# By-key attention stage: image context as one block-diagonal matmul, the matmuls of a step in another order

**Trace summary.** The page is one execution under the profiler, slowest core; times in us unless marked ns, Lnnn a source line. Parts: engine busy times, 40 slices in busy tenths (PEclk is TensorE's granted clock), DMA queues, the critical chain, the costliest instruction groups (busy, mean ns, idle before and its releaser), DMA issues.

```text
span 839.5 us, 18328 instructions
## 1 busy us (share of the span) xinstructions
PE 793.3 (94%) x7156; PEld 667.7 (80%) x7156; DVE 506.4 (60%) x1537; ACT 299.7 (36%) x705; POOL 124.2 (15%) x174
## 2 busy tenths in 40 slices
PE   4559899999999999999999999999999999999998
PEld 2336799859987699868998599877998689976988
DVE  6564745677375863858456763758637684656533
ACT  3504452154422453144421453134531445215330
POOL 2230120211111120211202111202202102001000
PEclk8658999999999999999999999999999999999999
DMA  7920031110401022000301004000220004000000
GB/s 227 252 82 24 2 95 48 30 34 5 141 15 28 26 60 82 21 23 24 116 27 42 21 13 134 20 23 25 75 68 22 3 25 134 8 5 20 5 1 23
DMA packets 36785, 42.53 MB, mean 51 GB/s; under 512 B 9335, under 2 KB 33815, under 8 KB 36509
## 3 DMA queue, kind: packets, MB, share of 16 engines
q1 hardware_dynamic: 35163, 38.21, 15.5%
q0 software_dynamic: 1536, 3.15, 1.3%
HBM read 13.47 MB, written 4.27 MB: 21 GB/s over the span
## 4 chain that ended last, share of the span: by engine, by line
PE 83%; DVE 9%; issue 3%; DMA 1%; ACT 1%; POOL 1%; SPq 1%; ACTq 0%; DVEq 0%; POOLq 0%
PE ps L863 40%; PE ps L1006 20%; PE ps L916 7%; PE ps L919 4%; PE ps L946 4%; PE ps L942 3%; PE ps L957 2%; DVE xn L594 2%; PE ps L869 2%; PE ps L907 1%; PE ps L875 1%; DVE x1t L604 1%; SPq L278 1%; DVE mx L626 1%; DVE hid L704 1%
## 5 line engine op out<-in xcount | busy, mean ns | idle before, releaser
L863 PE MATMUL ps<-x2t,w_hi 128*128 128x320 f32 (+2 forms) x1200 | 302.3, 316 | 0.9 <-DVE x2t L604 0.9
L863 PE MATMUL ps<-x2t,w_lo 128*128 128x320 f32 (+2 forms) x800 | 240.7, 310 | 0.0
L863 PEld LDWEIGHTS ps<-x2t,w_hi 128*128 128x128 f32 (+1 forms) x1200 | 202.3, 185 | 5.2 <-issue 1.4
L1006 PE MATMUL ps<-w_down,hid 128*128 128x192 f32 x960 | 189.9, 338 | 3.3 <-DVE h L714 2.0
L704 DVE TENSOR_TENSOR hid<-sg,ps 128x320 f32<-128x320 f32 x192 | 93.5, 487 | 145.0 <-PE ps L863 122.8
L1006 PEld LDWEIGHTS ps<-w_down,hid 128*128 128x128 f32 x960 | 152.9, 189 | 14.6 <-DVE h L714 2.3
L863 PEld LDWEIGHTS ps<-x2t,w_lo 128*128 128x128 f32 (+1 forms) x800 | 147.9, 185 | 2.4
L476 ACT ACTIVATE sg<-ps 128x320 f32<-128x320 f32 x192 | 83.5, 435 | 126.8 <-PE ps L863 125.1
L458 ACT ACTIVATE hid<-ps 128x612 f32<-128x612 f32 x96 | 65.4, 681 | 107.7 <-PE ps L919 107.7
L626 DVE TENSOR_REDUCE mx<-ps 128x4 f32<-128x612 f32 x96 | 75.9, 790 | 11.0 <-PE ps L919 8.0
L719 DVE SCALAR_TENSOR_TENSOR h<-ps,rt,h 128x192 f32<-128x192 f32 x120 | 50.0, 417 | 52.7 <-PE ps L1006 48.3
(11 more groups left out here) (112 smaller groups left out, 980.7 us busy)
## 6 DMA issues: line engine op xcount, KB each, us to landing
q_stack<-qk_parts SPq DMA_DIRECT2D x48, 160.0 KB, 3.0
k_stack<-qk_parts SPq DMA_DIRECT2D x48, 160.0 KB, 3.0
q_stack<-qk_parts SPq DMA_DIRECT2D x48, 80.0 KB, 2.4
k_stack<-qk_parts SPq DMA_DIRECT2D x48, 80.0 KB, 2.1
hid<-in_w_split SPq DMA_DIRECT2D x8, 458.0 KB, 8.1
patches<-in_patches SPq DMA_DIRECT2D x8, 384.0 KB, 3.0
out<-h SPq DMA_DIRECT2D x8, 384.0 KB
w_down<-in_w_down SPq DMA_DIRECT2D x1, 1152.0 KB, 14.0
```

The source lines that it names most:

```text
L863: ins = mm(out, l, r, start=(i == 0), stop=(i == 4))
L1006: ins = mm(ps[:, bank, 0:D], hid[:, CH * e + c, P * t:P * (t + 1)], w_down[:, CH * e + c], start=(c == 0), stop=(c == CH - 1))
```

**Starting point.**

| what | value |
|---|---|
| median of three runs | 843.8 us |
| profiled execution, its span | 841.34 us, 839.5 us |
| TensorE / VectorE / ScalarE busy | 793.3 / 506.4 / 299.7 us |
| by-key stage of the fourth group, 362.26 to 384.00 us | 21.74 us |
| busy there: TensorE / VectorE / ScalarE | 21.74 / 15.98 / 11.11 us |
| image context matmuls, 768 passes (two for each fp32 matmul) | 44.4 us |
| text exponentials, 96 of 128x612 | mean 0.681 us |

**Computes.**

```python
h = jnp.concatenate([tok_ref(x), txt_ref(x_txt)], axis=1)      # 25 image + 128 text positions
q, k, v = split_heads(n @ Wq.T + bq), ...                      # n = layernorm(h)
scores = jnp.einsum('bhid,bhjd->bhij', q, k) / 4 + chebyshev_bias
probs = jax.nn.softmax(scores, axis=-1)
ctx = jnp.einsum('bhij,bhjd->bhid', probs, v)
h = h + ctx
h = h + ffn(layernorm(h))          # a shared expert and three routed ones, gate/up/down
```

**Change tried.** The image values become a block-diagonal 128x128 matrix (four heads, 32 rows by 32 columns each, zeros elsewhere), so that one matmul over all 128 partitions replaces four of 32x32. VectorE fills it with four copies of 32 partitions instead of one copy. The image scores leave the bank of the text scores for columns 153 to 305 of the bank that takes the context; they therefore wait until the context of two steps before has been copied out of it. Text and image exponentials wait for their own scores. In iteration s TensorE runs text scores (s), a down unit if there is one, the transposes that stood at the end of iteration s-1, image context (s-1), image scores (s), text context (s-1). A down unit moves from step 9 to step 10.

```diff
-        v_img = sb("v_img", [P, NB, QUADS, 32])
+        v_img = sb("v_img", [P, NB, QUADS, P])
...
-        SLOT = [1, 3, 5, 9]
+        SLOT = [1, 3, 5, 10]
...
+            def exps_txt(g, s):
                 bank = 3 * (s % 2)
-                s2_done.wait(act, g, s + 1)
+                s2_txt.wait(act, g, s + 1)
                 if s >= 2:
                     pv_done.wait(act, g, s - 1)
                 nc.scalar.activation(prob_t[s % 2].rearrange("p (k h) c -> p k (h c)", k=2),
-                                     ps[:, bank:bank + 2, 0:2 * S], ACT.Exp, scale=0.25)
+                                     ps[:, bank:bank + 2, 0:2 * S], ACT.Exp, scale=0.25).then_inc(exp_txt.handle, 1)
+
+            def exps_img(g, s):
+                s2_img.wait(act, g, s + 1)
+                nc.scalar.activation(prob_i[s % 2], ps[:, PV_BANK[s % 2], S:2 * S], ACT.Exp, scale=0.25
+                                     ).then_inc(exp_img.handle, 1)
...
+                for s in range(NB * QUADS + 2):
                     if s < NB * QUADS:
-                        exps(g, s)
+                        exps_txt(g, s)
-                    for what, t in among(s):
+                    for what, t in among(s - 1):
                         if what == "x2":
                             high_x(g, t, x2t_done, x2_high, x2t, X2_BANK[t])
+                    if s < NB * QUADS:
+                        exps_img(g, s)
...
+                for i in range(4):
+                    q = slice(32 * i, 32 * i + 32)
+                    v.tensor_copy(v_img[q, :, :, 32 * i:32 * i + HD],
+                                  ps[q, 7, 0:D].rearrange("p (b t d) -> p b t d", b=NB, d=HD)
+                                  ).then_inc(v_img_done.handle, 1)
...
+            def txt_by_key(g, s):
                 if s % QUADS == 0:
                     nm_in[s // QUADS].wait(pe, g)
                 if s >= 2:
-                    exp_done.wait(pe, g, s - 1)
+                    exp_txt.wait(pe, g, s - 1)
+                scores_txt(*by_key(s), 3 * (s % 2)).then_inc(s2_txt.handle, 1)
+
+            def img_by_key(g, s):
                 if s >= 2:
                     pv_copied.wait(pe, g, s - 1)
+                scores_img(*by_key(s), PV_BANK[s % 2], S).then_inc(s2_img.handle, 1)
+
+            def context_img(g, s):
+                exp_img.wait(pe, g, s + 1)
+                mm(ps[:, PV_BANK[s % 2], 0:S], v_img[:, s // QUADS, s % QUADS], prob_i[s % 2], start=True, stop=False)
+
+            def context_txt(g, s):
+                b, t = s // QUADS, s % QUADS
+                exp_txt.wait(pe, g, s + 1)
                 for i in range(4):
+                    ins = mm(ps[32 * i:32 * i + 32, PV_BANK[s % 2], 0:S], v_txt[:, b, 4 * t + i], prob_t[s % 2][:, i],
+                             start=False, stop=True)
                 ins.then_inc(pv_done.handle, 1)
...
-                    if s:
-                        context(g, s - 1)
-                    for what, i in among(s):
+                    for what, i in among(s - 1):
                         event(what, i)
+                    if 0 < s <= NB * QUADS:
+                        context_img(g, s - 1)
+                    if s < NB * QUADS:
+                        img_by_key(g, s)
+                    if 0 < s <= NB * QUADS:
+                        context_txt(g, s - 1)
```

More of the change, by code:

```diff
@@ L158, in build @@
         v_mm, v_all_done, v_txt_done = count("v_mm", NB + 1), count("v_all_done", 1), count("v_txt_done", NB)
-        v_img_mm, v_img_done = count("v_img_mm", 1), count("v_img_done", 1)
+        v_img_mm, v_img_done = count("v_img_mm", 1), count("v_img_done", 4)
         s1_done, max_done = count("s1_done", NB * QUADS), count("max_done", NB * QUADS)
@@ L162, in build @@
         nm_in = [count(f"nm_in{b}", 16) for b in range(NB)]
-        s2_done, exp_done, pv_done, pv_copied = (count(n, NB * QUADS) for n in ("s2_done", "exp_done", "pv_done", "pv_copied"))
+        s2_txt, s2_img, exp_txt, exp_img, pv_done, pv_copied = (
+            count(n, NB * QUADS) for n in ("s2_txt", "s2_img", "exp_txt", "exp_img", "pv_done", "pv_copied"))
         ct_done, ct_recip, ct_norm, added = count("ct_done", T), count("ct_recip", T), count("ct_norm", T), count("added", T)
@@ L270, in exchange @@
             def exchange(n):
-                s2_done.wait(sp, n, 0)
+                s2_img.wait(sp, n, 0)
                 pass_waits(sp)
@@ L451, in mid_qk @@
                 nc.scalar.activation(qk_part(i, 1), qk_rest_of(i), ACT.Copy).then_inc(qk_mid.handle, 1)
-            def exps(g, s):
+            def exps_txt(g, s):
                 bank = 3 * (s % 2)
-                s2_done.wait(act, g, s + 1)
+                s2_txt.wait(act, g, s + 1)
                 if s >= 2:
@@ L458, in exps @@
                 nc.scalar.activation(prob_t[s % 2].rearrange("p (k h) c -> p k (h c)", k=2),
-                                     ps[:, bank:bank + 2, 0:2 * S], ACT.Exp, scale=0.25)
-                nc.scalar.activation(prob_i[s % 2], ps[:, bank, 2 * S:3 * S], ACT.Exp, scale=0.25
-                                     ).then_inc(exp_done.handle, 1)
+                                     ps[:, bank:bank + 2, 0:2 * S], ACT.Exp, scale=0.25).then_inc(exp_txt.handle, 1)
[3 more added lines that the diff above has]
+                                     ).then_inc(exp_img.handle, 1)
             def copy_logits(g):
@@ L523, in group @@
                     act.wait_ge(w_split, 8)
-                for s in range(NB * QUADS + 1):
+                for s in range(NB * QUADS + 2):
                     if s < NB * QUADS:
-                        exps(g, s)
-                    for what, t in among(s):
+                        exps_txt(g, s)
+                    for what, t in among(s - 1):
                         if what == "x2":
                             high_x(g, t, x2t_done, x2_high, x2t, X2_BANK[t])
+                    if s < NB * QUADS:
+                        exps_img(g, s)
                 if left:
@@ L618, in values @@
                 v_img_mm.wait(dve, g)
-                v.tensor_copy(v_img[:, :, :, 0:HD], ps[:, 7, 0:D].rearrange("p (b t d) -> p b t d", b=NB, d=HD)
-                              ).then_inc(v_img_done.handle, 1)
+                for i in range(4):
[3 more added lines that the diff above has]
+                                  ).then_inc(v_img_done.handle, 1)
             def maxima(g, s):
@@ L734, in _ @@
             v.memset(v_txt[:, :, :, HD:32], 0.0)
-            v.memset(v_img[:, :, :, HD:32], 0.0)
+            v.memset(v_img[:], 0.0)
             v.memset(ctxi[:], 1.0).then_inc(clear_done, 1)
@@ L740, in _ @@
                 rows = slice(32 * q, 32 * q + IMG)
-                ins = v.memset(v_img[rows, :, :, HD:HD + 1], 1.0)
+                ins = v.memset(v_img[rows, :, :, 32 * q + HD:32 * q + HD + 1], 1.0)
             ins.then_inc(consts_ready, 1)
@@ L910, in pick_img_values, with scores_txt, scores_img @@
                 ins.then_inc(v_img_mm.handle, 1)
-            def scores(left, right, rows, b, t, bank, done):
+            def scores_txt(left, right, rows, b, t, bank):
                 c = PAD * b
                 for i in range(4):
-                    mm(ps[:, bank + i // 2, S * (i % 2):S * (i % 2 + 1)], left[rows, 4 * t + i, c:c + TXT],
-                       right[rows, 4 * t + i, c:c + S], start=True, stop=True)
+                    ins = mm(ps[:, bank + i // 2, S * (i % 2):S * (i % 2 + 1)], left[rows, 4 * t + i, c:c + TXT],
+                             right[rows, 4 * t + i, c:c + S], start=True, stop=True)
+                return ins
+            def scores_img(left, right, rows, b, t, bank, at):
+                c = PAD * b
                 for i in range(4):
-                    ins = mm(ps[32 * i:32 * i + 32, bank, 2 * S:3 * S], left[rows, 4 * t + i, c + TXT:c + PAD],
+                    ins = mm(ps[32 * i:32 * i + 32, bank, at:at + S], left[rows, 4 * t + i, c + TXT:c + PAD],
                              right[rows, 4 * t + i, c:c + S], start=True, stop=True)
-                ins.then_inc(done.handle, 1)
+                return ins
             def scores_by_query(g, s):
@@ L925, in scores_by_query, with by_key @@
                     max_done.wait(pe, g, s - 1)
-                scores(q_stack, k_stack, slice(0, MAX0), s // QUADS, s % QUADS, 2 * (s % 2), s1_done)
-            def scores_by_key(g, s):
+                of = (q_stack, k_stack, slice(0, MAX0), s // QUADS, s % QUADS, 2 * (s % 2))
+                scores_txt(*of)
+                scores_img(*of, 2 * S).then_inc(s1_done.handle, 1)
+            def by_key(s):
+                return (k_stack, q_stack, slice(0, P), s // QUADS, s % QUADS)
+            def txt_by_key(g, s):
                 if s % QUADS == 0:
@@ L931, in scores_by_key @@
                 if s >= 2:
-                    exp_done.wait(pe, g, s - 1)
[L933 to L938, removed]
+                    exp_txt.wait(pe, g, s - 1)
```

(24 more changed lines are left out.)

**Forecast.** TensorE was taken to bound the by-key stage. Waits of 3.0 us against 1.6 saved made 1.4 us a group, 11 over eight groups, giving 854 us, with a range of 843 to 864.

**Effect.** The edit cost 1.5% of the run time.

The changed kernel takes 855.61 us, the median of four runs (854.71 to 856.40), against 842.77 us before (841.09 to 844.55, four runs): 1.0152 times the time before, 95% interval 1.0125 to 1.0178. The profiled execution took 855.58 us, with a span of 853.8 us against 839.5.

The account below looks back on a forecast made before the run.

Parts of the forecast that it names:

- new waits: By-key stage on TensorE: image scores wait for the context copy of step s-2, 3.0 us a group against 1.6 saved.
- The wait at step 6 of a stage: TensorE before the image scores: copy 2.6 us behind the context transposes, 1.4 us of work there, so 1.2 us wait.
- that at step 9: TensorE at step 9: VectorE's chain also holds the x2 split, 3.9 against 2.05 us, a wait of 1.85.
- the copy comes in time elsewhere: By-key steps other than 6 and 9: VectorE's context copy just comes in time, so no wait was counted.
- The saving: TensorE in the by-key stage: 0.08 us on eight steps and 0.25 on four, 1.6 us a group.
- a step without a down unit: TensorE, 1.21 us before: 0.08 us saved, counted on eight steps a group.
- the image context was to fall: TensorE's tiled image context, 0.39 us, becomes one full matmul of two passes, 0.30 us.
- a step with a unit: TensorE steps holding a down unit: 0.25 us saved, counted on four steps a group.
- the account of where one array form meets another: Image scores cost 0.18 us meeting a full matmul, 0.08 before text context; sorting saves 0.10 and about as much behind the unit.
- about as much behind the unit: TensorE behind a down unit: sorting saves about as much as the 0.10 us at the image scores.
- 1.4 us for each group: Net loss in each group: 3.0 us of waits against 1.6 saved, 11 us over eight groups.

**Why the prediction was right.**

The forecast was 854 us, slower, because new waits outweigh what the new matmul order saves. That is what happened: 855.61 us against 842.77.

- The main cause is that the image scores wait for a context copy for which VectorE is late: 22.6 us in sixteen waits, two in each group, that the kernel before did not have. With two down units moved into these waits on TensorE, and nothing else changed, the kernel took 838.43 us; with the image scores back in the text scores' bank, so that they need no copy, 834.77 us.
- The wait at step 6 of a stage (of twelve, counted from 0) was put at 1.2 us and is 1.07 in groups 2 to 8; that at step 9 was put at 1.85 and is 1.79. Both were sums of rows before: the time VectorE needs from the context transposes to the copy, less the work TensorE has meanwhile. For step 6, 2.6 less 1.4 us was predicted and 2.62 less 1.55 is measured. The chain has the same length after (1.66 us from reciprocal to combine). That the copy comes in time elsewhere was not quite right: a down unit behind the stage waits 0.33 us for the last copy, and the transposes behind that 0.12 more than before. 3.0 us was predicted for a group, 3.31 measured.
- The saving was mis-sized. For a step without a down unit 0.08 us was counted and 0.09 measured, but that was luck: the image context was to fall from 0.39 to 0.30 us and takes 0.40, while the text scores, from which nothing was expected, fell from 0.37 to 0.28. For a step with a unit 0.25 was counted and 0.42 measured, so a group saves 2.42 us and not 1.6. The step that failed is the account of where one array form meets another: it counted 0.10 us at the image scores, which came, and about as much behind the unit, which was 0.16, but not the 0.09 of the text scores, which take longer when a matmul in 32-column form follows. With the block-diagonal matmul alone, in the old order, the kernel took 839.75 us, and a group's stage without its waits was 0.56 us shorter; the remaining 1.86 is what the new order is left with.
- The clock was left out. In the profiled execution TensorE's granted clock falls to 1.2 GHz just behind the wait at step 9 in three of the seven groups with down units, and those stages take 27.2 us instead of 25.62: 1.6 each, 4.8 in all, with a stage that is otherwise the same. With matmuls whose result nobody reads put into that wait, the traced execution had no such stretch in these seven stages, but one in the first stage; the median time fell by 1.5 us only, to 854.08. That the idle time brings the clock down fits this and is not shown.
- The errors cancel. Seven groups at 0.89 us are 6.2, three falls of the clock 4.8, the first group 1.34, and 1.4 lies around the first group's stage: 13.8 of the 14.3 us between the two profiled spans. The prediction had 1.4 us for each group, 11 in all. The waits were foreseen; that the total came so near was luck, since the saving missed (0.8 us a group) and the clock left out nearly make up for each other.

Why the image scores wait at all, when they go to other columns than those being copied, no run here shows: none left the wait out. The Trainium skill, in "PSUM — Partial Sum Buffer", Terms, says that a TensorE write and a VectorE read of the same bank and quadrant (32 partitions) at once are an error; no run here shows that.

**What to carry to other kernels.**

Where a change moves an output into a bank that another engine empties, compare the new distance from that release to its use with the longest stretch of work that engine does in between, step by step: here 1.99 us of VectorE work stood before the copy in one step and 2.29 in another, and VectorE's mean load of 74% in the kernel before (15.98 of 21.74 us) said nothing of it. Put work that the wait does not concern, here the down units, where the wait falls. Count changes between array forms in a step: here the matmul in the cheaper form was worth 0.56 us a group, and the 1.86 that the sorted order is left with is three times that.

**What the runs showed that was not expected.**

A full matmul ran shorter or longer here by what stood next to it: four text score matmuls take 0.28 us ahead of a full matmul and 0.37 ahead of matmuls in 32 columns. And idle time of 1.79 us on TensorE, 3.9 us after one of 1.07, was followed by a stretch at half clock in three of the seven groups with down units, and by none in four, with the same instructions at the same distances; what tells them apart no run shows. Such stretches also stood in the first stage and behind the last one in executions of other kernels here, about 1.2 to 1.7 us each, so two single executions that differ by that much may differ by the clock alone.
